# Normalised tiles turned by SyncE's DMA instead of TensorE in an RWKV block with a quantised FFN

## The diff under test

From block 2 on, the four tiles of norm A and of norm B, and in all blocks those of norm C, are transposed by SyncE: one `dma_start_transpose` for each tile, from `z[j]` straight into `TA`, `TB` or `TC`. ScalarE and VectorE then apply scale and shift in place in SBUF; for norm C they do so in two parts, tiles 0 to 2 and tile 3. `TA` is wider (528 instead of 514 columns), with the tokens from column 16 on. In blocks 0 and 1 norms A and B are still turned by TensorE.

The same diff holds other changes. The plan of the attention steps is shifted by some units; the last k and v groups of a block move behind the last tile's down steps, and one receptance group less stands there. In block 1 the third mix is interleaved with the scans. At the start, Wr is loaded ahead of Wk and Wv, and in block 0 norm B is finished tile by tile. The gate weights (`load_a`, 16 and up) are issued ahead of the loads of the next tokens, except in block 1.

```diff
-    p = dict(k=KU, v=[u + 1 for u in KU], o=[base + 12 + 2 * i + i // 4 for i in range(8)],
+    p = dict(k=KU[:7] + [43 if b == 2 else 47], v=[u + 1 for u in KU[:7]] + [44 if b == 2 else 48], o=[base + 12 + 2 * i + i // 4 for i in range(8)],
              nw=base + 28, zb=base + 28, tb=base + 33, sums=base + 34,
              fr=[base + 35 + i + 2 * (i // 4) for i in range(8)],
              add=[base + 34 + j for j in range(4)], x=base + 39)
     if b == 2:
-        p.update(bn=[2, 3, 4, 5], rs=9, z=[10] * 4, tr=14,
+        p.update(bn=[2, 3, 4, 5], rs=9, z=[10] * 4, za=[11] * 4, tr=14,
                  mix=[14 + n for n in range(16)] + [64 + 2 * c for c in range(8)],
                  r=[84 + 3 * c for c in range(8)], t=[84 + 3 * c for c in range(8)])
     else:
-        p.update(bn=[0, 1, 2, 3], rs=6, z=[7, 7, 8, 8], tr=11, mix=[11 + n for n in range(24)],
-                 r=[48] * 4 + [64 + 2 * (c - 3) for c in range(4, 8)],
-                 t=[64, 65, 66, 67] + [64 + 2 * (c - 3) for c in range(4, 8)])
+        p.update(bn=[0, 1, 2, 3], rs=5, z=[6, 6, 7, 7], za=[7, 7, 8, 8], tr=11,
+                 mix=[11 + n for n in range(24)],
+                 r=[48] * 3 + [64 + 2 * (c - 3) for c in range(3, 8)],
+                 t=[64, 64] + [65 + 2 * (c - 3) if c > 3 else 65 for c in range(2, 8)])
     return p
...
-        TA = T("TA", [128, KT, 514], BF16)
+        TA = T("TA", [128, KT, 528], BF16)
...
                 p = PLAN[b]
-                yield p["tr"]
-                if b == 0:
-                    pe.wait_ge(c_id, 16)
-                pe.wait_ge(v_zA, 4 * b + 4)
-                for cp in range(4):
-                    out = enter(b, cp)
-                    transposes(out, z, cp).then_inc(p_trA, 1)
+                if b < 2:
+                    yield p["tr"]
+                    if b == 0:
+                        pe.wait_ge(c_id, 16)
+                    pe.wait_ge(v_zA, 4 * b + 4)
+                    for cp in range(4):
+                        out = enter(b, cp)
+                        transposes(out, z, cp).then_inc(p_trA, 1)
                 for c in range(0 if b else KT):
...
-                if w == 0 and b >= 2:
-                    turn_c(b, 2)
-                    turn_c(b, 3)
...
             def evict_turned(b, kind, gcol, bcol, cp, trn, count):
-                act.wait_ge(trn, 4 * b + cp + 1)
-                i = cp + (36 if kind == "B" else 0)
-                v = ps[banks[b, i][0]][:].bitcast(BF16)
+                if b < 2:
+                    act.wait_ge(trn, 4 * b + cp + 1)
+                    v = ps[banks[b, cp + (36 if kind == "B" else 0)][0]][:].bitcast(BF16)
+                else:
+                    act.wait_ge(d_trB if kind == "B" else d_trA, 64 * (b - 1))
                 for c in range(2):
-                    act.activation(out=tad(2 * cp + c), in_=v[:, 512 * c:512 * (c + 1)],
+                    src = v[:, 512 * c:512 * (c + 1)] if b < 2 else tad(2 * cp + c)
+                    act.activation(out=tad(2 * cp + c), in_=src,
                                    func=AF.Identity, scale=vcol(gcol, 2 * cp + c),
...
-            def evict_c(b, r, c):
-                o = 512 * c + 256 * r
-                act.activation(out=turned_of(b)[:, o:o + 256],
-                               in_=ps[2 * r + c // 4][:].bitcast(BF16)[
-                                   :, 256 * (c % 4):256 * (c % 4 + 1)],
-                               func=AF.Identity, scale=vcol(G3, c),
-                               bias=vcol(B3, c)).then_inc(a_evC, 1)
+            def evict_c(b, last):
+                act.wait_ge(d_trC3 if last else d_trC, 16 * (b + 1) if last else 48 * (b + 1))
+                o, n = (384, 128) if last else (0, 384)
+                for c in range(4):
+                    h = turned_of(b)[:, 512 * c + o:512 * c + o + n]
+                    act.activation(out=h, in_=h, func=AF.Identity, scale=vcol(G3, c),
+                                   bias=vcol(B3, c)).then_inc(a_evC, 1)
...
+            def normal_b(b, j):
+                if b < 2:
+                    ve.wait_ge(a_rsB, j + 1 if b == 0 else 5)
+                if j == 0:
+                    if b < 2:
+                        ve.wait_ge(p_trA, 4 * b + 4)
+                    else:
+                        ve.wait_ge(d_trC, 48 * b)
+                        ve.wait_ge(d_trC3, 16 * b)
+                normal("B", j, acc[b % 2][j][:], 0, v_zB)
...
-            po.dma_start(out=hid[:, 0:2048], in_=wkvd[0]).then_inc(ldH[0], 16)
+            load_f(0, wrd[0])
             po.wait_ge(x_in[TT - 1], 16)
-            for c in range(1, KT):
+            for i in range(1, 4):
+                load_f(i, wrd[i])
+            for c in range(KT):
                 po.dma_start(out=hid[:, 2048 * c:2048 * (c + 1)], in_=wkvd[c]).then_inc(ldH[c], 16)
-            for i in range(4):
-                load_f(i, wrd[i])
...
+            def turn(out, j, done):
+                sp.dma_start_transpose(out=out, in_=z[j][:]).then_inc(done, 16)
+
+            def turn_c(b, j):
+                if j == 0:
+                    sp.wait_ge(p_up, 32 * POS[(0, 0) if b == 0 else (1, 0) if b == 1 else (b - 1, 1)]
+                               + 32)
+                sp.wait_ge(v_zC, 4 * b + j + 1)
+                turn(turned_of(b)[:].rearrange("p (c t) -> p c t", c=KT)[:, :, 128 * j:128 * (j + 1)],
+                     j, d_trC3 if j == 3 else d_trC)
+
             def attention(b):
                 p = PLAN[b]
+                for j in range(TT if b >= 2 else 0):
+                    yield p["za"][j]
+                    if j == 0:
+                        sp.wait_ge(p_fr, 8 * b)
+                        sp.wait_ge(v_TB, 8 * b)
+                    sp.wait_ge(v_zA, 4 * b + j + 1)
+                    turn(TA[:, :, 16 + 128 * j:16 + 128 * (j + 1)], j, d_trA)
                 for c in range(KT):
                     yield p["v"][c]
...
-                for j in range(TT):
-                    yield p["x"]
-                    if b + 1 < NB:
-                        load_x(b + 1, j)
-                for hf in range(2):
+                for j in range(TT if b >= 2 else 0):
+                    yield p["zb"] + 2
+                    if j == 0:
+                        sp.wait_ge(v_mix, 24 * b + 24)
+                    sp.wait_ge(v_zB, 4 * b + j + 1)
+                    turn(TA[:, :, 16 + 128 * j:16 + 128 * (j + 1)], j, d_trB)
+                for i in range(3):
+                    if i == (0 if b == 1 else 1):
+                        for j in range(TT):
+                            yield p["x"]
+                            if b + 1 < NB:
+                                load_x(b + 1, j)
+                        continue
+                    hf = 1 if i == 2 else 0
                     yield p["fr"][4 * hf + 3]
-                    for i in range(2):
-                        n = 16 + 2 * hf + i + NA
+                    for n in range(16 + 2 * hf + NA, 18 + 2 * hf + NA):
                         if n < 20:
...
                         rows.to(pos, 44 + j)
+                        if w == 0 and j == 2:
+                            turn_c(b, 0)
+                            turn_c(b, 1)
                     for q in range(first, 8):
                         next_load(pos, 24 + q)
+                        if w == 0 and q in (5, 7):
+                            turn_c(b, q // 2)
```

More of the change, by code:

```diff
@@ L74, in plan_of @@
     if b == 1:
-        return dict(bn=[0, 1, 2, 3], rs=4, z=[4, 4, 5, 5], tr=6,
-                    mix=[6 + n // 2 for n in range(24)],
+        return dict(bn=[1, 2, 3, 4], rs=5, z=[6, 6, 7, 7], tr=9,
+                    mix=[9 + n // 2 for n in range(16)] + [17 + 2 * c for c in range(8)],
                     k=[16 + 2 * c for c in range(8)], v=[17 + 2 * c for c in range(8)],
@@ L196, in build_program @@
         p_trA, p_kv, p_r, p_o = sem("p_trA"), sem("p_kv"), sem("p_r"), sem("p_o")
-        p_trB, p_fr, p_trC = sem("p_trB"), sem("p_fr"), sem("p_trC")
+        p_trB, p_fr, d_trA = sem("p_trB"), sem("p_fr"), sem("d_trA")
         p_up, p_q, p_dn, p_sc = sem("p_up"), sem("p_q"), sem("p_dn"), sem("p_sc")
@@ L202, in build_program @@
         a_tr, a_evB, a_fr, a_up = sem("a_tr"), sem("a_evB"), sem("a_fr"), sem("a_up")
+        d_trB, d_trC, d_trC3 = sem("d_trB"), sem("d_trC"), sem("d_trC3")
         a_lnB, a_rsB = sem("a_lnB"), sem("a_rsB")
@@ L216, in build_program @@
         vcol = lambda o, c: vec[:, o + c:o + c + 1]
-        tad = lambda c: TA[:, c, 2:514]
-        tap = lambda c: TA[:, c, 1:513]
+        tad = lambda c: TA[:, c, 16:528]
+        tap = lambda c: TA[:, c, 15:527]
         half = lambda t, hf: t[:, 512 * hf:512 * (hf + 1)]
@@ L321, in build_program @@
             order = list(range(48))
+            if b >= 2:
+                order = list(range(4, 36)) + list(range(40, 48))
             if b == 0:
@@ L438, in attention @@
                     ins.then_inc(p_o, 1)
[L439 to L443, removed]
+                if b < 2:
```

(115 more changed lines are left out.)

## What the kernel has to compute

```python
# layer norm _ln, token shift _shift (row t gets row t-1), D = 1024
xn = _ln(x, ln1_g, ln1_b);  xp = _shift(xn)              # "norm A"
k = (xn * mix_k + xp * (1 - mix_k)) @ Wk                 # Wk, Wv, Wr, Wo: 1024 x 1024
v = (xn * mix_v + xp * (1 - mix_v)) @ Wv
r = sigmoid((xn * mix_r + xp * (1 - mix_r)) @ Wr)
wkv = scan over tokens: a = ew*a + exp(k)*v, b = ew*b + exp(k), out a / (b + 1e-8)
x1 = x + r * wkv @ Wo
yn = _ln(x1, ln2_g, ln2_b);  yp = _shift(yn)             # "norm B"
kk = square(relu((0.5 * yn + 0.5 * yp) @ Wfk))           # 1024 x 4096
x = layernorm(x + x1 + sigmoid(yn @ Wfr) * (kk @ Wfv))   # Wfv 4096 x 1024
h = layernorm(x) * ln_gamma + ln_beta                    # "norm C", the FFN norm
y = silu(h @ dequant(fc1_q) + fc1_bias)                  # 1024 x 4096
x = layernorm(x + x + 0.5 * (y @ dequant(fc2_q) + fc2_bias))
```

## Baseline

| what | value |
|---|---|
| time, median of 3 runs | 2583.46 us |
| time of the profiled execution | 2586.78 us |
| its span on the slowest core | 2585.1 us (other cores from 2553.4 us) |
| busy share TensorE, VectorE, ScalarE, GpSimd | 93%, 47%, 33%, 8% |
| chain that ended last | TensorE 84%, DMA 6%, VectorE 5% |
| 0 to 100 us: TensorE busy, DMA share | 40.6 us of 100, 0.94 and 1.03 in the two halves |
| 150 to 250 us | 95.1 us of 100, DMA share 1.01 |
| 520 to 700 us | 169.3 us of 180, DMA share 0.93 |
| 1200 to 1500 us | 290.0 us of 300, DMA share 0.49 |
| granted clock of TensorE from 150 us on | 0.96 to 1.00 |

### Its profile

How to read it: one execution, slowest core, us unless ns; L and a number is a source line. 1 busy time by engine, 2 the same in 40 slices (tenths; PEclk the granted TensorE clock), 3 DMA queues, 4 the chain that set the end, 5 groups by cost and what they waited for, 6 DMA issues and landing times.

```text
span 2585.1 us, 37904 instructions; the slowest of 8 cores (2553.4 to 2585.1 us)
## 1 busy us (share of the span) xinstructions
PE 2413.2 (93%) x11421; PEld 1115.1 (43%) x11648; DVE 1224.5 (47%) x2222; ACT 864.0 (33%) x1403; POOL 204.9 (8%) x168
## 2 busy tenths in 40 slices
PE   1879989889998999989998999989999999999998
PEld 0344444334443444444444444444444444444443
DVE  4677555666432663345632565317542456222203
ACT  3355144241221624134331534206242252413050
POOL 1020210021010001100011001100011000110010
PEclk7989999999999999999999999999999999999999
DMA  9989858999845545464444544445444554445443
GB/s 201 197 190 218 161 159 169 222 192 226 229 157 171 179 139 163 140 197 157 144 151 159 188 147 147 151 146 200 147 139 147 181 181 156 136 146 174 142 141 123
DMA packets 119245, 433.82 MB, mean 168 GB/s; under 512 B 13648, under 2 KB 13648, under 8 KB 119056
## 3 DMA queue, kind: packets, MB, share of 16 engines
q1 hardware_dynamic: 104656, 378.95, 44.7%
q0 software_dynamic: 14400, 52.44, 13.8%
HBM read 422.94 MB, written 60.82 MB: 187 GB/s over the span
## 4 chain that ended last, share of the span: by engine, by line
PE 84%; DMA 6%; DVE 5%; issue 2%; ACT 1%; SPq 1%; POOL 0%; DVEq 0%; ACTq 0%; POOLq 0%
PE ps L495 33%; PE ps L515 30%; PE ps L371 4%; PE ps L454 4%; PE ps L435 4%; PE ps L417 4%; PE ps L410 4%; DMA wA<-s_fr 2%; DMA wF<-wr 2%; PE ps L356 1%; PE ps L544 1%; DMA s_fv<-wF 1%; DMA x<-xcore 1%; DMA wF<-wfv 0%; SPq L1317 0%
## 5 line engine op out<-in xcount | busy, mean ns | idle before, releaser
L515 PE MATMUL ps<-wF,hid 128*128 128x512 bf16 x3998 | 918.1, 381 | 11.5 <-DMA wF<-wfv 4.9
L515 PEld LDWEIGHTS ps<-wF,hid 128*128 128x128 bf16 x4096 | 401.2, 98 | 492.8 <-issue 18.2
L495 PE MATMUL ps<-TC,wF 128*128 128x512 bf16 x2000 | 456.0, 381 | 14.5 <-ACT TB L726 6.5
L495 PE MATMUL ps<-TB,wF 128*128 128x512 bf16 x2000 | 449.6, 380 | 6.5 <-DVE TC L1065 2.6
L495 PEld LDWEIGHTS ps<-TC,wF 128*128 128x128 bf16 x2048 | 200.8, 98 | 254.5 <-issue 20.0
L495 PEld LDWEIGHTS ps<-TB,wF 128*128 128x128 bf16 x2048 | 200.3, 98 | 245.4 <-issue 7.1
L766 ACT ACTIVATE hid<-ps,vec 128x512 bf16<-128x512 f32 x256 | 175.8, 687 | 345.5 <-PE ps L495 343.6
L1077 DVE SCALAR_TENSOR_TENSOR acc<-acc,ps 128x512 f32<-128x512 f32 x64 | 43.7, 687 | 417.7 <-PE ps L515 417.6
L764 ACT ACTIVATE hid<-ps 128x512 bf16<-128x512 f32 x256 | 152.3, 595 | 214.2 <-PE ps L495 214.2
L1225 POOL TENSOR_TENSOR acc<-acc,b2q 128x1024 f32<-128x1024 f32 x32 | 75.5, 2360 | 1466.0 <-ACT acc L735 1466.0
L1129 DVE TENSOR_TENSOR hid<-hid 128x512 bf16<-128x512 bf16 x256 | 108.2, 427 | 112.9 <-ACT hid L764 112.2
(11 more groups left out here) (121 smaller groups left out, 1943.3 us busy)
## 6 DMA issues: line engine op xcount, KB each, us to landing
wF<-s_w SPq DMA_DIRECT2D x224, 512.0 KB, 3.5
wF<-s_fk SPq DMA_DIRECT2D x112, 512.0 KB, 4.1
wF<-s_fv SPq DMA_DIRECT2D x96, 512.0 KB, 3.5
wA<-s_kv SPq DMA_DIRECT2D x56, 512.0 KB, 4.7
x<-xcore SPq DMA_DIRECT2D x32, 512.0 KB, 7.8
wF<-wfv POOLq DMA_DIRECT2D x32, 512.0 KB, 9.2
wF<-q POOLq DMA_DIRECT2D x32, 512.0 KB, 11.2
s_w<-wF SPq DMA_DIRECT2D x32, 512.0 KB, 10.1
```

Of the source, the lines that this page charges most:

```text
L495: ins = pe.matmul(ps[m % 4][:], tile[:, o:o + 128], src[:, 512 * k:512 * (k + 1)], start=(i == 0), stop=(i == KT - 1))
L515: ins = pe.matmul(ps[j][:], hid[:, 512 * m + 128 * j:512 * m + 128 * (j + 1)], tile[:, 512 * u:512 * (u + 1)], start=(m == 0), stop=(m == 31))
```

## Measured

Run time went down by 1.6%.

The changed kernel takes 2540.59 us in the median, where the kernel before takes 2583.45 us beside it: ratio 0.9839, 95% interval 0.9814 to 0.9864, so 43 us or, by the ratio, 1.6% less. Each median includes one slow execution; the ratio leaves these out. The profiled execution took 2539.7 us, its span on the slowest core is 2538.2 us. 2509 us was forecast, a gain of 74 us.

What follows compares the result with a forecast made beforehand. TensorE was taken to bound the kernel, so gains come from its stream or waits: 2583 - 45 (transposes) - 20 (gate weights) - 6 (FFN norm waits) - 20 (start) + 17 (added delays) = 2509 us, between 2465 and 2565.

Steps and rivals of the forecast that it cites:

- 17 charged for six ends and SyncE's order: Attention FFN ends of blocks 2 to 7: 2 us each, 12 us added, plus 5 us for SyncE held up in order.
- Norm C (the FFN norm) by DMA about breaks even: FFN norm, all blocks: 256 transposes leaving TensorE gain 17.8 us, against 17 us added for ends and SyncE.
- The charge of 2 us for each of six ends: Attention FFN ends, blocks 2 to 7: last tile's transpose lies on the path, partly hidden by a moved matmul group; 12 us.
- The landing of the last tile: Attention FFN ends, blocks 2 to 7: transposing DMA estimated at 4 us behind queued loads, against under 1 us on TensorE.
- Norms A and B give the 27 us that their rows cost: First and second norm, blocks 2 to 7: 192 + 192 transposes leave TensorE, 26.9 us at 35.8 us for 512.
- The gate loads give 20 us: SyncE issues gate weights ahead of token loads: most of the 31.4 us wait for s_fr goes, counted as 20 us.
- The start gives 20 us: Start: Wr earlier ends most of 32.7 us, block 0 norm by norm part of 35.4; only 20 credited, DMA being busy.
- the waits for the turned FFN norm of blocks 0 and 1: TensorE's waits in blocks 0 and 1, part of 6.5 + 7.7 us, were to give 6 us.
- The way to lose, a transposing DMA of 15 us a tile: 80 slow tiles hold up SyncE's weight loads and six FFN starts: about 2640 us; slower by over 2% had 0.12.

## Looking back

### Why the forecast had the right direction and too large a gain

The main cause of the measured gain is not the transposes but the order of SyncE's queue. With one gate tile and one k/v tile issued ahead of the next four token loads as the only change, the kernel took 2549.73 us, 35 us less than the kernel before beside it; the whole change gives 43 us. With this order alone taken back out of the changed kernel, 27 us were lost.

The forecast's sum, grouped, against what was measured (us gained):

| part | forecast | measured |
|---|---|---|
| norms A and B of blocks 2 to 7 off TensorE | 27 | 15.5 (traces) |
| norm C: 18 off TensorE, less 17 charged for six ends and SyncE's order | 1 | -18 for blocks 2 to 7 (run) |
| gate loads ahead of the tokens | 20 | 35 alone, 27 within the changed kernel (runs) |
| start, and norm C of blocks 0 and 1 | 26 | 10.5 (traces) |
| sum | 74 | 43 |

Three parts were too large and one too small, and the errors partly cancel: that the time came out inside the range (2465 to 2565 us) owes something to luck.

- **Norm C (the FFN norm) by DMA about breaks even.** This step was furthest off. Put back on TensorE in blocks 2 to 7, norm C makes the changed kernel 18 us faster (2522.44 us), with 192 transposes more on TensorE. The charge of 2 us for each of six ends was too small. With norm C on TensorE the way from the last down matmul of a block's attention FFN to the first up matmul of its quantised one is 10.3 to 10.6 us in blocks 2 to 6 and 8.0 us in block 7; by DMA it is 11.4 to 15.2 us and 10.5 us, 3 us more for each end in the mean. In blocks 2 to 6 TensorE stands still there for 2 to 5 us, and after it the clock is at half (1.2 GHz) for 3.4 us, in block 5 for 6.8 us. The landing of the last tile was forecast at 4 us and took 3.1 to 6.1 us. With the last two transposes issued ahead of the four weight loads that stood before and between them, it lands in 3.1 us everywhere and the kernel took 2531.04 us: that queue is 10 of the 18 us. What the sum left out besides is that the scaling of tiles 0 to 2 stands on ScalarE before the eviction that frees the PSUM bank of the last matmuls that fill the gap, so the filling stops before its work is done; this is read from the traces.
- **Norms A and B give the 27 us that their rows cost.** They left TensorE, but gave less. Between the kernel with the new order alone and the one with the new order and A and B by DMA (norm C of blocks 2 to 7 on TensorE in both), the stages from the first quantised FFN of block 1 on are 15.5 us shorter (1861.8 against 1846.3 us in the traces); other small moves of the plan are in that difference. Part of the reason is that the price was too high. It was taken from 35.8 us for all 512 transposes, and those of blocks 0 and 1 were slower: the 384 of blocks 2 to 7 alone are busy for 23.4 us. And a group's last pieces overlap the next matmuls. In the kernel with the new order alone 32 pieces hold up TensorE for 1.79 us:

```profile
1055.21 1.95 PE L356 MATMUL ps<-identsb,z 128*128 128x128 bf16 x32
1057.00 1.24 PE L515 MATMUL ps<-wF,hid 128*128 128x512 bf16 x5
```

  The eleven such groups that fell in these stages cost 19.7 us. Where the last 4 us went is not shown.
- **The gate loads give 20 us.** Too little: all of the 31.4 us of waits for the gate weights went, and 35 us came from it; in the kernel before TensorE also ran some work at half clock after each wait. Put behind the tokens again in the changed kernel, they cost 27 us.
- **The start gives 20 us, the waits for the turned FFN norm of blocks 0 and 1 another 6 us.** Too much: the start and the first three stages together are 10.5 us shorter, and the attention of block 0 itself only 4.8 us. The same stretch took 682.4 and 684.7 us in two traces with the old start and 669.7 to 674.9 us in four with the new one. The wait of 32.7 us for Wr went, but 17.0 us of wait for Wo came instead. The windows of the changed kernel (length, then busy us of TensorE, weight loads, VectorE, ScalarE, GpSimd, then granted clock, DMA share, GB/s) show DMA at its limit throughout and, in the third, TensorE standing still for Wo with the clock down:

```profile
20.00:40.00 20.00, 12.92 (x55) 6.18 (x56) 14.57 (x23) 13.31 (x20) 7.91 (x14) 1.00 1.01 173
40.00:60.00 20.00, 17.58 (x75) 7.44 (x72) 11.05 (x16) 15.67 (x25) 1.59 (x3) 0.91 1.04 216
60.00:80.00 20.00, 3.00 (x9) 1.09 (x8) 5.75 (x9) 1.35 (x2) 0.00 (x0) 0.56 1.02 223
```

- **The way to lose, a transposing DMA of 15 us a tile,** did not come in blocks 2 to 7: with no loads ahead a tile lands 3.1 us after its issue, and the median of all 80 is 3.4 us. One tile of norm C in block 0, where DMA was 1.02 busy, took 13.1 us; what that cost is not shown.

That the measured parts add up to 43 us is no check of its own. The new order alone (35 us), everything else but norm C of blocks 2 to 7 (27 us between 2549.73 and 2522.44 us) and that norm C (18 us back) are steps from kernel to kernel, so they add up by construction, to 44 us with the kernel before at 2584.58 us and to 43 us with its 2583.45 us beside the changed kernel. The order and norm C are measured by runs of their own; the split of the 27 us between norms A and B and the start is read from traces.

### What to carry to other kernels

Here two tiles of 128 tokens by 1024 channels, 16 pieces, took TensorE about 1 us, and the scaling followed at once; by DMA a tile cost no TensorE time but mostly 3 to 6 us of delay. That lost where the next stage waits for the last tile (norm C), and seems to have paid where the tile has slack of several units (norms A and B, which were not run without the small moves of the plan). A queue that issues both early and late needed loads in one order is worth looking at first: two weight loads moved ahead of four token loads gave most of this gain. And work that is to fill a gap has to be followed to the buffers it needs: if the engine that frees them waits for the same transfer, the filling stops.

### What the runs showed of the hardware

A transposing DMA keeps the DMA engines busy for longer than its bytes suggest. The hardware queue's line of the page (packets, MB, share of 16 engines), first before and then changed:

```profile
q1 hardware_dynamic: 104656, 378.95, 44.7%
```

```profile
q1 hardware_dynamic: 189136, 399.93, 50.2%
```

80 tiles added 84,480 packets, 1056 a tile, and 20.98 MB. The time of the packets rose from 0.447 x 2585.1 = 1155.5 us to 0.502 x 2538.2 = 1274.2 us: 118.7 us for 20.98 MB is 177 GB/s, against 378.95 MB in 1155.5 us, 328 GB/s, for the plain transfers. This gives the transposes too little time, since the plain packets ran somewhat faster in the changed kernel: added up from the trace's packet records, the packets of 256 B, nearly all of them the transposes', took 136 us there, 154 GB/s. A tile of 256 KB lands 3.1 us after its issue at best, and a plain store of the same size in 2.2 us; SyncE's issue takes 1.22 us, against 0.32 us for a plain load of 512 KB. The Trainium skill, in "Advanced Engine Details and Errata", section "X-Bar Transpose (TRN2)", says that on TRN2 transposing DMAs are as fast as regular ones. This trace does not agree: by packet time they moved about half as many bytes in a second, from SBUF to SBUF in tiles of 256 KB. The packets differ too (the profile's page counts 13,648 under 512 B before and 98,128 after, and the plain loads move 4 KB in one), and no run separates the transposing from the size of the packets.
